# Layer 1 of a graph attention kernel: a two-sided product, row sums of their own, and work shared between ScalarE and VectorE

**Profiler page.** One profiled execution on the slowest core, in us unless ns is written; L12 is line 12 of the kernel. 1 busy time (PEld: TensorE's weight loads), 2 busy tenths in 40 slices (PEclk: granted clock), 3 DMA queues, 4 the chain that ended last, 5 costly groups with the idle time before them and its releaser, 6 DMA issues.

```text
span 3740.2 us, 57630 instructions
## 1 busy us (share of the span) xinstructions
PE 3425.2 (92%) x21978; PEld 1504.1 (40%) x21978; DVE 3418.5 (91%) x5107; ACT 3125.3 (84%) x3188; POOL 208.3 (6%) x159
## 2 busy tenths in 40 slices
PE   4298989899898989899999999999999999999997
PEld 4133333333333333344343443333443434444776
DVE  6799999999999899999999998898999999978887
ACT  5688888888888755899999999998999999986765
POOL 0000000000000000000000000100000000000243
PEclk9599999999999999999999999999999999999998
DMA  9887877787787611112112211111112212212763
GB/s 306 312 284 256 269 243 261 250 263 253 257 266 246 213 46 46 66 61 79 68 68 74 74 68 69 68 68 57 68 69 75 74 68 72 77 68 103 256 225 103
DMA packets 124116, 546.95 MB, mean 146 GB/s; under 512 B 21440, under 2 KB 25536, under 8 KB 91072
## 3 DMA queue, kind: packets, MB, share of 16 engines
q1 hardware_dynamic: 121776, 541.18, 42.9%
q10 hardware_dynamic: 2064, 2.10, 0.3%
HBM read 474.02 MB, written 69.21 MB: 145 GB/s over the span
## 4 chain that ended last, share of the span: by engine, by line
PE 46%; DVE 30%; issue 13%; ACT 7%; DMA 2%; SPq 1%; POOL 0%; DVEq 0%; POOLq 0%; ACTq 0%
PE banks L1154 22%; DVE scrap L748 16%; PE banks L1137 11%; DVE banks L826 10%; PE banks L1247 6%; PE banks L1127 3%; ACT prob L583 3%; DMA ring<-in_adj 2%; ACT banks L574 2%; PE banks L1116 1%; ACT ring L491 1%; ACT rows L496 1%; DVE part_max L748 0%; PE banks L1191 0%; PE banks L1053 0%
## 5 line engine op out<-in xcount | busy, mean ns | idle before, releaser
L1154 PE MATMUL banks<-prob,h_mem 128*64 128x512 f32 (+1 forms) x6144 | 2070.2, 611 | 16.3 <-ACT prob L583 12.7
L748 DVE CUSTOM_DVE_ANT_0 scrap<-ring,t_row 128x1024 int8<-128x1024 int8 x1536 | 1834.9, 1223 | 28.6 <-ACT ring L491 16.2
L826 DVE SCALAR_TENSOR_TENSOR banks<-rows,nb_col 128x1024 f32<-128x1024 f32 x936 | 1208.8, 1293 | 187.9 <-ACT prob L583 113.5
L583 ACT ACTIVATE prob<-banks,t_col 128x1024 f32<-128x1024 f32 x936 | 1040.5, 1112 | 256.8 <-PE banks L1137 255.5
L1137 PE MATMUL banks<-big_diag,ring 128*128 128x128 bf16 x12288 | 953.8, 221 | 134.7 <-DVE banks L826 134.0
L1137 PEld LDWEIGHTS banks<-big_diag,ring 128*128 128x128 fp8e4 x12288 | 696.1, 98 | 944.6 <-DVE banks L826 571.3
L583 ACT ACTIVATE prob<-banks,at_col 128x1024 f32<-128x1024 f32 x600 | 667.6, 1114 | 106.9 <-PE banks L1137 93.9
L574 ACT ACTIVATE banks<-rows,tb_col 128x1024 f32<-128x1024 f32 x600 | 669.7, 1116 | 0.1
L1154 PEld LDWEIGHTS banks<-prob,h_mem 128*64 128x64 f32 (+1 forms) x6144 | 447.4, 136 | 446.6 <-issue 311.4
L491 ACT ACTIVATE ring<-ring 128x1024 int8<-128x1024 int32 x512 | 537.3, 1050 | 64.0 <-DMA ring<-in_adj 63.9
L1247 PE MATMUL banks<-adj_f,x_parts 128*128 128x512 f32 x1024 | 253.1, 409 | 24.6 <-DVE adj_f L964 21.4
(11 more groups left out here) (172 smaller groups left out, 872.3 us busy)
## 6 DMA issues: line engine op xcount, KB each, us to landing
ring<-in_adj SPq DMA_DIRECT2D x512, 512.0 KB, 4.4
ring<-mask_bytes SPq DMA_DIRECT2D x192, 1024.0 KB, 4.8
mask_bytes<-ring SPq DMA_DIRECT2D x64, 1024.0 KB, 7.5
out_x<-x_cur SPq DMA_DIRECT2D x8, 256.0 KB, 3.7
prob<-in_L_gnn_a SPq DMA_DIRECT2D x6, 0.2 KB, 7.8
prob<-in_L_gnn_W SPq DMA_DIRECT2D x3, 16.0 KB, 8.0
x_cur<-in_x ACTq DMA_DIRECT2D x1, 0.2 KB, 13.2
prob<-in_L_gnn_U SPq DMA_DIRECT2D x1, 16.0 KB, 7.5
```

What stands on the lines that cost most here:

```text
L583: act.activation(prob[:, k % PROBS, :], z(k), ACT.Exp, bias=shift[:, lp, jb:jb + 1]).then_inc(exp_done, 1)
L748: dve.tensor_tensor_reduce(scrap[:, no % 2, :], chunk(g)[:, b, :], t_row[:, W * c:W * c + W], 1.0, -3.0e38, ALU.add, ALU.max, part_max[:, ...
L826: dve.scalar_tensor_tensor(out=z(k), in0=rows[:, S % 2, 0, :], scalar=nb_col[:, lp, jb:jb + 1], in1=rows[:, v % 2, 1, :], op0=ALU.max, op1 ...
L1154: last = pe.matmul(into, held_in, prob[:, k % PROBS, BANK * h:BANK * h + BANK], start=fresh, stop=False, skip_group_check=True)
```

**Timings so far.**

| | before |
|---|---|
| time, median of 3 | 3744.31 us |
| time of the profiled execution | 3742.22 us |
| its span | 3740.2 us |
| busy: PE, DVE, ACT | 3425.2, 3418.5, 3125.3 us |
| L826 DVE, a score | 936 x 1293 ns |
| L748 DVE, a row maximum | 1536 x 1223 ns |
| L583 ACT, an exp of a step whose score VectorE made | 936 x 1112 ns |
| L574 ACT, a relu score | 600 x 1116 ns |
| L491 ACT, a byte block | 512 x 1050 ns |
| L1154 PE, product with the probabilities | 6144 x 611 ns |
| L1137 PE, edge masks | 12288 x 221 ns |
| DMA busy in 200 to 1200 us | 0.78 to 0.81 |

**Computes.**

```python
# layer 1
scores = (x @ W @ a1)[:, None] + (entity_embs @ W @ a2)[None, :]
e = where(scores > 0, scores, 0.2 * scores)
e = where(adj > 0, e, -9e15)
attention = softmax(e, axis=1)
h = elu(attention @ entity_embs + x)
x = layernorm(x + h)
# layers 2 and 3: the same with h = elu(attention @ (x @ W))
# layer 4: x = layernorm(x + relu((adj.T @ x) @ U.T / adj.sum(0)[:, None]))
```

**Modification.** In layer 1 the product uses 64 columns of `x_aug` in place of 65 (the 65th column of ones is gone), and the two halves of a block's 1024 queries go to partitions 0 to 63 and 64 to 127 of one bank, as in layers 2 and 3. The row sums come from matmuls of their own: ones of 32 columns against four quarters of 256 queries, each on its own column group of 32. Scores of odd steps are made by ScalarE's relu, and odd byte blocks from the 72nd on by VectorE. Rows without an edge are added by matmuls into the sums (`add_empty`), where VectorE did it when a stage was finished.

```diff
     def by_relu(k):
         L, s, u = k // KT, k % KT // TS, k % TS
-        if L == 0 or L == LAYERS - 1 and s == NS - 1:
+        if L == LAYERS - 1 and s == NS - 1:
             return False
-        return u % 8 not in (2, 5, 7)
+        return u % 2 == 1 if L == 0 else u % 8 not in (2, 5, 7)
...
+    def by_vector(n):
+        return n >= EARLY0 and n % 2 == 1
...
+            def to_bytes(n):
+                g, b = n // SB, n % SB
+                dve.wait_ge(pieces_in[n % PIECES], 16 * (n // PIECES + 1))
+                if before_of[g] is not None:
+                    dve.wait_ge(mask_done, SB * (before_of[g] + 1))
+                    dve.wait_ge(stored[slot_of[g]], 16 * fills_of[before_of[g]])
+                dve.tensor_scalar(chunk(g)[:, b, :], piece(n), -float(NO_EDGE), float(NO_EDGE), ALU.mult, ALU.add)\
+                   .then_inc(bytes_by_v, 1)
...
@@ scalar, in the loop over the steps @@
-                        if L == 0 and k + EARLY0 < SB * CH:
+                        if L == 0 and k + EARLY0 < SB * CH and not by_vector(k + EARLY0):
                             to_bytes(k + EARLY0)
@@ vector, in the loop, after the row maxima @@
+                        if L == 0 and k + EARLY0 < SB * CH and by_vector(k + EARLY0):
+                            to_bytes(k + EARLY0)
@@ vector, when a stage is finished @@
                 if i == 0:
                     dve.wait_ge(fill_copied, fill_no[("turn", S, 1)] + 1)
-                    if L == 0:
-                        then(dve.tensor_tensor(o, h_sum[:, 0:F].unsqueeze(1).to_broadcast([P, SB, F]),
-                                               wide(empty[:, blocks]), ALU.mult))
-                        then(dve.tensor_tensor(y, y, o, ALU.add))
-                        then(dve.scalar_tensor_tensor(out=den, in0=empty[:, blocks], scalar=float(N), in1=den,
-                                                      op0=ALU.mult, op1=ALU.add))
@@ tensor, add @@
                 for h in range(2):
-                    if L == 0:
-                        into, held_in = banks[0:FA, 4 + h, :], h_ent[:, jb, :]
-                    else:
-                        into, held_in = banks[F * h:F * h + F, 6, :], x_aug[:, jb, :]
-                    last = pe.matmul(into, held_in, prob[:, k % PROBS, BANK * h:BANK * h + BANK], start=fresh,
+                    last = pe.matmul(banks[F * h:F * h + F, 6, :], x_aug[:, jb, :],
+                                     prob[:, k % PROBS, BANK * h:BANK * h + BANK], start=fresh,
                                      stop=False, skip_group_check=True)
                 last.then_inc(pv_done, 1)
+                if L == 0:
+                    for q in range(4):
+                        last = pe.matmul(banks[32 * q:32 * q + 32, 5, 0:QUARTER], ones[:, 0:32],
+                                         prob[:, k % PROBS, QUARTER * q:QUARTER * q + QUARTER], start=fresh,
+                                         stop=False, skip_group_check=True)
+                    last.then_inc(den_done, 1)
```

More of the change, by code:

```diff
@@ L21 @@
 BANK = 512
+QUARTER = 256
 PARTS = 3
@@ L78, in build @@
         maxes_to.append((maxes_to[-1] if k else 0) + (not by_relu(k)))
+    def by_vector(n):
+        return n >= EARLY0 and n % 2 == 1
+    bytes_a, bytes_v = [], []
+    for n in range(KT):
+        bytes_a.append((bytes_a[-1] if n else 0) + (not by_vector(n)))
+        bytes_v.append((bytes_v[-1] if n else 0) + by_vector(n))
     def two_part(S):
@@ L191, in build @@
         prob = attention_only.enter_context(nc.sbuf_tensor("prob", [P, PROBS, W], F32))
-        h_mem = attention_only.enter_context(nc.sbuf_tensor("h_mem", [P, NB * FA], F32))
+        h_mem = attention_only.enter_context(nc.sbuf_tensor("h_mem", [P, NB * F], F32))
         attention_only.close()
@@ L196, in build @@
         agg_t = sb("agg_t", [P, 2, W], F32)
-        spare = sb("spare", [P, NB * FA + PROBS * W + 4 * W - SB * W - 2 * W], F32)
+        spare = sb("spare", [P, NB * F + PROBS * W + 4 * W - SB * W - 2 * W], F32)
         ring = sb("ring", [P, (SLOTS0 * SB + 4 * PIECES) * W], I8)
         x_cur = sb("x_cur", [P, NB, F], F32)
-        acc_t = sb("acc_t", [P, BANK], F32)
+        rows_sb = sb("rows_sb", [P, 2, BANK], BF16)
         acc_sb = sb("acc_sb", [P, SB, FA], F32)
@@ L220, in build @@
         at_col = sb("at_col", [P, 2, NB], F32)
-        empty = sb("empty", [P, NB], F32)
+        count_rows = sb("count_rows", [P, 32], BF16)
         part_max = sb("part_max", [P, 2, SB, NS], F32)
@@ L232, in build @@
         t_top = sb("t_top", [P, 2 * LAYERS], F32)
-        h_sum = sb("h_sum", [P, FA], F32)
+        h_sum = sb("h_sum", [P, F], F32)
         half = sb("half", [P, SB], F32)
-        h_ent = h_mem[:, :].rearrange("p (b f) -> p b f", f=FA)
-        x_aug = h_mem[:, 0:NB * F].rearrange("p (b f) -> p b f", f=F)
+        x_aug = h_mem[:, :].rearrange("p (b f) -> p b f", f=F)
+        acc_t = e_x[:, :, :].rearrange("p b f -> p (b f)")
+        den_t = e_o[:, 0:SB // 2, :].rearrange("p b f -> p (b f)")
         bytes_end = SLOTS0 * SB * W
@@ L251, in build @@
         held_at = bytes_end + SB * W
-        rows_sb = ring[:, held_at:held_at + 4 * BANK].bitcast(BF16).rearrange("p (i w) -> p i w", i=2)
-        t_rows = ring[:, held_at + 4 * BANK:held_at + 6 * BANK].bitcast(BF16)
+        t_rows = ring[:, held_at:held_at + 2 * BANK].bitcast(BF16)
         big_tmp = rows[:, :, :, :].rearrange("p i k w -> p (i k w)").rearrange("p (b f) -> p b f", f=F)
@@ L265, in build @@
         part_rows = 3 * PARTS
-        rows_sb0 = acc_t[:, 0:BANK // 2].bitcast(BF16)
         low = [32 * h for h in range(2)]
@@ L302, in build @@
         pieces_in = [sem(f"pieces_in{i}") for i in range(PIECES)]
-        conv_done = sem("conv_done")
+        bytes_by_a = sem("bytes_by_a")
+        bytes_by_v = sem("bytes_by_v")
         stored = [sem(f"stored{i}") for i in range(SLOTS0)]
@@ L323, in build @@
         pv_done = sem("pv_done")
+        den_done = sem("den_done")
         acc_copied = sem("acc_copied")
@@ L346, in build, with block_there, chunk_there @@
         block = ctx.enter_context(nc.Block())
+        def block_there(engine, n):
+            if by_vector(n):
+                engine.wait_ge(bytes_by_v, bytes_v[n])
+            else:
+                engine.wait_ge(bytes_by_a, bytes_a[n])
+        def chunk_there(engine, g):
+            block_there(engine, SB * g + SB - 1)
+            block_there(engine, SB * g + SB - 2)
         LOADS_IN = 16 * (3 * LAYERS + 1)
-        CONSTS = 11
+        CONSTS = 10
         @block.sync
@@ L357, in _ @@
             sp.dma_start(ut, UT).then_inc(weights_in, 16)
-            sp.dma_start(h_ent[:, :, 0:F], ent.rearrange("(b p) f -> p b f", p=P)).then_inc(ent_in, 16)
+            sp.dma_start(x_aug, ent.rearrange("(b p) f -> p b f", p=P)).then_inc(ent_in, 16)
             def store(g):
-                sp.wait_ge(conv_done, SB * (g + 1))
+                chunk_there(sp, g)
                 sp.dma_start(mask_dram[g, :, :], chunk(g).rearrange("p b w -> p (b w)"))\
@@ L366, in _ @@
                 if n >= PIECES:
-                    sp.wait_ge(conv_done, n - PIECES + 1)
+                    block_there(sp, n - PIECES)
                 g, b = n // SB, n % SB
@@ L376, in _ @@
                 if held_by is None:
-                    sp.wait_ge(conv_done, SB * CH)
+                    chunk_there(sp, CH - 1)
                 elif held_by < 3 * CH:
@@ L408, in _ @@
             pool.memset(half[:, :], -0.5).then_inc(consts_done, 1)
-            pool.memset(h_ent[:, :, F:FA], 1.0).then_inc(consts_done, 1)
             pool.wait_ge(ident_step, 1)
@@ L491, in to_bytes @@
                 act.activation(chunk(g)[:, b, :], piece(n), ACT.Copy, bias=float(NO_EDGE), scale=-float(NO_EDGE))\
-                   .then_inc(conv_done, 1)
+                   .then_inc(bytes_by_a, 1)
             def copy_fill(name, to, width):
@@ L505, in copy_parts @@
                 act.wait_ge(fill_done, fill_no[("parts", v)] + 1)
[L506 to L509, removed]
+                act.activation(rows_sb[0:64, v % 2, :], misc_b[0:64, 0:BANK], ACT.Copy)\
                    .then_inc(fill_copied, 1)
@@ L515, in copy_t_row @@
                     if c == 0:
-                        act.wait_ge(conv_done, SB * CH)
+                        chunk_there(act, CH - 1)
                     for at in low:
@@ L537, in copy_acc @@
                         act.wait_ge(st_done, S)
+                if early:
+                    act.wait_ge(sums_split, S // NS + 1)
+                if S == NS * LAYERS - 1:
+                    act.wait_ge(parts_done, 2)
                 if S < NS:
-                    act.activation(acc_t[0:FA, :], banks[0:FA, 4, :], ACT.Copy)
-                    act.activation(e_x[0:FA, :, :].rearrange("p b f -> p (b f)"), banks[0:FA, 5, :], ACT.Copy)\
-                       .then_inc(acc_copied, 1)
-                else:
```

(71 more changed lines are left out.)

2 lines of the change are left out of this document (removed).

**Effect.** The kernel now needs 1.4% less time.

The changed kernel takes 3691.68 us (median of 4 runs, 3689.56 to 3692.57) beside 3744.81 us for the kernel before in the same runs. The ratio is 0.9855, with a 95% interval of 0.9838 to 0.9872: faster by about 53 us, or 1.4%, where 3645 us was forecast.

What follows compares the result with a forecast made beforehand. It took VectorE to set layer 1's 2.53 us step, TensorE close behind, and all three engines near 2.2 to 2.3 us afterwards. 88 plus 14 us off 3744 gave 3642, rounded to 3645 us, range 3595 to 3715.

Steps and rivals of the forecast that it cites:

- VectorE bounds the step before, TensorE close behind: Layer 1's loop before: VectorE sets the 2.53 us step, its operations summing to 205.4 us per 79 steps; TensorE close behind.
- A byte block (int32 edges made into bytes) on VectorE costs 0.34 us a step: Layer 1, VectorE: gains half a byte block at 0.34 us, loses 0.65 us of scores; 2.53 becomes about 2.22 us.
- TensorE needs about 2.3 us a step, with 0.5 us for the row sums: Layer 1, TensorE: product 1.08, row sums 0.5, masks 0.55 and half of a 0.39 us spread make about 2.3 us.
- A step of 2.33 us: Layer 1: three engines near 2.2 to 2.3 us with only two score buffers give a 2.33 us step.
- 0.20 us less a step in some 440 steps, 88 us: Layer 1 before its last 70 steps: the step gets 0.20 us shorter in some 440 steps, 88 us in all.
- The first stage as the others: Start of layer 1: no term of its own; the 0.20 us a step was applied to some 440 steps alike.
- The last stage, 14 us: Last 70 steps of layer 1, without byte blocks and with ScalarE idle: 0.2 us a step less, 14 us.
- The row sums on four column groups might not overlap (3880 us): Layer 1, TensorE: row sums cost about 1.1 us a step, TensorE 2.8 us, total about 3880 us; slower had chance 0.11.
- DMA grows to about 88% busy and should hold: Data loads: DMA rises to about 88% busy and should still not limit the kernel.

**Why the prediction was right in direction and range, and 47 us too low.**

The forecast was 100 us less, and 53 came. The change makes layer 1 faster because VectorE no longer makes every score: it had set the pace, with 2.34 us a step and then 14 us of work in each stage (1024 query rows, 64 steps) to finish the stage before. Sharing its scores with ScalarE takes 54 us off by itself, from 3745.58 to 3691.36 us. TensorE then sets the pace. The new product with its row sums makes TensorE's pair of steps 4.58 us instead of 4.76, but the change also lengthened the turns, the matmuls that transpose the sums at a stage's end, from 0.24 to 2.70 us each, two a stage, and they give that gain back. With the turns alone put back to transposes the kernel took 3646.98 us instead of 3691.68: they cost 45 us, nearly half of the 99 us that the rest of the change gives.

- **VectorE bounds the step before, TensorE close behind.** Held. With the new product alone, and all scores on VectorE, the step stayed at 2.34 us and the kernel took 3774.23 us. With the sharing alone, and the product of before, it took 3691.36 us, as fast as the whole change.
- **A byte block (int32 edges made into bytes) on VectorE costs 0.34 us a step, taken from a one-source pass of 0.686 us.** Held: 687 ns each, in every second step.
- **TensorE needs about 2.3 us a step, with 0.5 us for the row sums.** Held: 2.29 us. The row sums are 0.57 us from start to start, 0.07 more than estimated, and the product 1.01, 0.07 less than the 1.08 us that was put down; the two cancel. The Trainium skill, TensorEngine Tiling (Array Packing), Key Properties, says that a change of tiling mode drains TensorE. The trace shows a group of masks at 0.55 us beside the two-sided product and 0.45 us beside the full-width one, which agrees in sign; no run here isolates it. The forecast took the product of before as 1.87 us and the new one with its row sums as 1.08 + 0.5 us, 0.29 us less. From start to start the product of before and its masks take 2.17 us and the new product, row sums and masks 2.13; with what stands between, the pairs of steps above give 0.09 us a step.
- **A step of 2.33 us, because three engines with two score buffers would not reach the largest single sum.** Too careful: TensorE ran without a gap in ordinary steps at 2.29 us.
- **0.20 us less a step in some 440 steps, 88 us.** This step failed. The 2.53 us of before is the mean over a stage, with the stage's end in it, and so is what was worked out for VectorE. TensorE's 2.3 us came from ordinary steps alone, and the sum had no term for the stage's end on that engine. The missing term is the turn: from 0.24 to 2.70 us, twice a stage, 2 x 2.46 x 8 = 39 us, and stretches at 1.2 GHz behind the turns of all stages but one. It was in the diff of the whole kernel, as a transpose replaced by fp32 matmuls in two parts, and was not costed. The stages measured 164.1 us before and about 157.1 after, 7 us less instead of 12.8; with the turns put back to transposes they measured 152.1, 12.0 us less. Of those 12 us the ordinary step, which went from 2.34 to 2.29 us, gives only 3; the rest is for the most part VectorE's finishing work, which no longer adds to the stage.
- **The first stage as the others.** It gave almost nothing: it ended at 317.5 us instead of 319.0. VectorE has no finishing work in it in the kernel before, and 64 steps from about 165 us were done in 154 us, 2.4 us a step.
- **The last stage, 14 us.** 176.1 us became 163.1, 13.0 us. That this is close to the forecast is luck: with the turns put back to transposes it was 157.2 us, 18.9 us less, and the turns took 5.9 of it. The same holds for the whole: 3646.98 us with those turns is near the forecast of 3645, with a first stage that gave 2 us instead of 13 and a last one that gave 19 instead of 14.
- **The row sums on four column groups might not overlap (3880 us).** Did not come: 8 matmuls of 256 columns fit in 0.57 us. The figure was too low for its own terms: 2.3 us with 1.1 in place of 0.5 is 2.9 us a step and not 2.8, near 3930 us.
- **DMA grows to about 88% busy and should hold.** It held, but did not grow: its busy share was 0.77 to 0.81 in 200 to 1200 us, against 0.78 to 0.81 before.

The turn is dear because it became 16 instructions, half of them for one column each. In the kernel after, a pair that turns 64 columns takes 0.36 us from start to start (636.70 to 637.06) and a pair that produces a single column still 0.31 us (637.06 to 637.37). The Trainium skill, TensorEngine Tiling (Array Packing), Instruction Overhead, states it so: "A matmul with free_dim=1 has same latency as free_dim=60"; the trace agrees to within 0.05 us a pair. Six transposes of one pass each do the same work in 0.52 us.

**What to carry to other kernels.**

When work is moved off the engine that sets the pace, cost the next engine's whole list from start to start, the rare parts at the ends of stages too: 5 to 6 us in every 157 us stage were worth 45 us here. And do not compare a mean that has the stage's end in it with ordinary steps that have none.

A product folded onto both sides of the array gains what remains after the sums that it no longer carries. Here that was 0.09 us a step, and its turns ate it: with the product of before the kernel took 3691.36 us, with the new one 3691.68, and with the new one and short turns 3646.98. Judge such a part once what it drags along is cheap. Replace a transpose by matmuls only after counting instructions, since a one-column fp32 matmul takes nearly as long as one of 64 columns.

**What the runs showed of the hardware.**

- Row sums of 8 fp32 matmul instructions on four column groups of 32, 256 columns each, take 0.57 us from start to start; the four matmuls of 512 columns on two column groups take 1.01 us, against 1.72 us for the four of 65 columns of weights in the product of before.
- After the turns with one-column matmuls (2.70 us of them, with TensorE shown as busy throughout) the granted clock fell to 1.2 GHz for some microseconds, a mean of 0.84 in a 10 us stretch. It did not do so after every turn: in the stage from 475.4 us it stayed at 2.4 GHz. With 0.52 us of transposes in their place it stayed at 2.4 GHz in the stretches read. Why it falls after some turns and not after others stays open.
- ScalarE's copy of a turned block waits for the turn in its own order of work: 40.9 us in 14 times from 200 to 1300 us, and 9.0 us in 13 times with the short turns.
- VectorE turns a 128x1024 block of int32 into bytes in 687 ns, where ScalarE takes 1046 ns.
